# Transposed answers on the query side of a linear attention, beside a graph network's edge pass

## The chip, the cores and the metric

The kernel runs on one core of a Trainium2 chip. The metric is the device time of one execution in microseconds (us). The core's engines are TensorE (PE in the profile, its weight loads PEld), VectorE (DVE), ScalarE (ACT), GpSimd (POOL) and SyncE (SP), each with its own queue of instructions, in program order; they meet at semaphores.

## What is computed

A layer of a graph transformer on 3125 nodes of 256 features: a graph attention over 103,125 edges, a mixing layer (attention by the second-order expansion of its kernel), and a mixture of eight experts. The change is in the mixing layer, whose reference is, shortened:

```python
q, k, v = (qkv[0], qkv[1], qkv[2])
v1 = concatenate([ones, v], axis=-1)                 # 33 columns a head, the first for the normaliser
qn = _normalize(q * scale) * (scale * temperature)
kn = _normalize(k) * scale
vN = v1 / N
kv_mod = einsum('bhni,bhnj,bhne->bhije', kn, kn, vN)
kv = einsum('bhnd,bhne->bhde', kn, vN)
vsum = sum(vN, axis=-2)
y = A * einsum('bhni,bhnj,bhije->bhne', qn, qn, kv_mod) + scale**2 * Bc * einsum('bhnd,bhde->bhne', qn, kv) + scale**4 * Cc * vsum
y_norm, y = (y[..., :1], y[..., 1:])
y = y / y_norm
out = transpose(y).reshape(B, N, H * D)
return out @ Wproj.T + bproj
```

There are 8 heads of 32 dimensions. The features of a query are the squares of its 496 pair sums, in 4 blocks of 124.

## The kernel before

The program has stages: projections (`stage_project`), the edge pass together with the mixing layer (`stage_edges_and_mix`), a merge of the edge parts, a graph feed-forward stage and the experts. The change is in the second.

The edge pass has 126 tiles. For each, GpSimd gathers eight blocks of rows into a ring of four tiles (L681), waiting for the slot's readers; TensorE spreads the queries (L1061) and finds the next tiles' places (L1053 to L1055); VectorE multiplies and adds up (L751, L758, two halves each), weighs half of the slots (L779) and folds the weighted values (L787 and on); ScalarE takes the exponentials and weighs the other four slots (L985).

Into each tile's four quarters (`c` 0 to 3) one step of the mixing layer is woven, by hand, on each engine: `micro_steps(n, c)` names it. There are 26 units of 9 steps for the keys, 10 steps that make the coefficients, then 26 units of 9 steps for the queries (a unit is 125 nodes; unit u's sums run while unit u+1 is prepared), then a short end.

A query unit goes so. Steps 0 to 7: TensorE makes the pair sums of head k (`q_first`, L1143, bf16, 96 rows, weights 124 columns, 125 streamed), ScalarE squares them into `phi_q` (L1020). One step later `q_last` adds the head's sums: for each of the 4 blocks, the features are the weights (125 columns) and the head's accumulated `g_acc` (33 columns) is streamed (L1160), f32, which the trace shows as two passes each. Ahead of them, in step 1, come the constant (L1150: a row of ones as weights, 264 columns streamed) and the linear and diagonal parts (L1154: `qT` as weights, `coef` streamed, 132 columns). All of this collects in `bank_g`, with the 125 nodes on the partitions and 8 x 33 columns. After step 8 VectorE takes the reciprocal of the 8 normalisers (L901), in the next unit's step 0 it divides (`divide`, L867, 125 x 256), TensorE turns the answers (`turn_y`, L1176), ScalarE copies them to `yT` (L1029), and in step 1 TensorE projects them (`project`, L1134). VectorE adds the bias (L873) and the input (L878).

The coefficients are made once (`coef`, L1113, L1121 on TensorE; L854 to L863 on VectorE). SP's queue loads blocks (L690, L691), query windows (L696) and x. The key side has its own sums (L1097) and twice a unit a projection of a later unit (`late`, L1068, 512 and 256 columns).

## Time and profile before

| what | us |
|---|---|
| median of 3 runs | 3091.39 (3080.82 to 3113.91) |
| profiled execution | 3064.15 |
| its span in the trace | 3062.1 |
| TensorE busy | 2241.1 (73%) |
| its weight loads | 1837.0 (60%) |
| VectorE busy | 1865.0 (61%) |
| ScalarE busy | 1237.5 (40%) |
| GpSimd busy | 1324.3 (43%) |
| granted TensorE clock, mean over the span | 0.672 of 2.4 GHz |

The profiled execution is shorter than each of the three runs shown, so differences are worked out against it and carried to the median. The busy time of a matmul in the profile is modelled at its end and overlaps the next one's, so where passes run in a row, the time of the row is read, not the mean of one. Idle time is put down to the event that ended it; "remote" is an event that the profile names no instruction for.

### The profile page before, as it was taken

To read this page: it belongs to the slowest core of one execution; us is meant where nothing else is said; L and a number is where in the kernel's file an instruction comes from. 1 tells how busy PE (TensorE), PEld (TensorE's weight loads), DVE (VectorE), ACT (ScalarE), POOL (GpSimd) and SP (SyncE) were. 2 spreads that over 40 slices of the span, in tenths; PEclk is the share of its full clock that TensorE was granted. 3 is DMA by queue.
4 is the path that set the end of the run, shared out by engine and by line. 5 is a ranking of instruction groups with operands and counts; after the bars stand their busy time and mean duration, and the time that the engine had idled before them with its cause. 6 is when DMAs were issued, how large, how long until landed. Compare 5 with 4: busy or idle time off the path is not lost. (4 is left out here: it accounts for less than half of the span.)

```text
span 3062.1 us, 40390 instructions
## 1 busy us (share of the span) xinstructions
PE 2241.1 (73%) x10491; PEld 1837.0 (60%) x10491; DVE 1865.0 (61%) x4255; ACT 1237.5 (40%) x3985; POOL 1324.3 (43%) x1283
## 2 busy tenths in 40 slices
PE   4727787777877777877778878236679913999996
PEld 2316566565655666776667767222368813888885
DVE  5538787787787776767666767863369951112111
ACT  0115454454454444554444554456645401222221
POOL 0046665565656656556455656625400034222222
PEclk8855655565565555555555555559789956999998
DMA  5355555555555656556455655634340033666664
GB/s 134 130 151 167 169 169 146 161 169 160 164 163 165 186 152 184 160 161 175 140 162 151 181 158 171 195 85 119 103 181 0 1 125 105 200 195 185 196 194 123
DMA packets 258974, 462.38 MB, mean 151 GB/s; under 512 B 49923, under 2 KB 178199, under 8 KB 258721
## 3 DMA queue, kind: packets, MB, share of 16 engines
q0 software_dynamic: 96256, 279.21, 32.5%
q1 hardware_dynamic: 130315, 151.11, 15.9%
q10 hardware_dynamic: 32214, 29.97, 3.2%
q8 instruction: 67, 1.10, 0.1%
q14 instruction: 122, 1.00, 0.1%
HBM read 401.92 MB, written 61.40 MB: 151 GB/s over the span
## 5 line engine op out<-in xcount | busy, mean ns | idle before, releaser
L681 POOL DMA_INDIRECT ring<-kv_tab,idx x1008 | 1067.6, 1059 | 895.2 <-ACT val L985 426.2
L985 ACT ACTIVATE val<-ring,val 128x64 f32<-128x64 f32 x2016 | 532.9, 339 | 58.8 <-DVE part L798 39.0
L1061 PE MATMUL q_ps<-q_win,spread 128*128 128x256 f32 x252 | 144.8, 677 | 221.1 <-DVE prod L751 176.6
L751 DVE TENSOR_TENSOR prod<-ring,q_ps 128x1024 f32<-128x1024 f32 x252 | 301.8, 1216 | 3.0 <-remote 3.0
L758 DVE TENSOR_REDUCE score<-prod 128x16 f32<-128x1024 f32 x252 | 301.3, 1214 | 0.1
L1942 POOL DMA_INDIRECT x_sum<-e_yw,to x64 | 99.7, 1558 | 379.5 <-DVE e_yw L1977 202.2
L787 DVE TENSOR_TENSOR val<-val 128x1040 f32<-128x1040 f32 x126 | 156.4, 1241 | 174.3 <-ACT val L985 167.0
L1994 ACT ACTIVATE e_hT<-e_h,small 128x256 f32<-128x256 f32 x256 | 107.7, 472 | 341.1 <-PE e_h L2021 341.1
L2021 PE MATMUL e_h<-e_xT,e_w 128*128 128x256 f32 x1024 | 228.5, 382 | 0.0
L1973 DVE TENSOR_TENSOR e_y<-e_yps,e_b 128x512 f32<-128x512 f32 x32 | 22.1, 692 | 337.9 <-PE e_yps L2037 337.9
L2037 PE MATMUL e_yps<-e_w,e_hT 128*128 128x256 f32 x1024 | 226.3, 379 | 0.9 <-issue 0.9
L1061 PEld LDWEIGHTS q_ps<-q_win,spread 128*128 128x128 f32 x252 | 64.1, 311 | 256.3 <-issue 255.6
L2037 PEld LDWEIGHTS e_yps<-e_w,e_hT 128*128 128x128 f32 x1024 | 194.5, 190 | 27.7 <-issue 1.3
L2021 PEld LDWEIGHTS e_h<-e_xT,e_w 128*128 128x128 f32 x1024 | 193.7, 192 | 25.8 <-issue 0.4
L1160 PEld LDWEIGHTS bank_g<-g_acc,xn_buf 124*125 124x125 f32 x800 | 180.7, 328 | 21.1 <-issue 14.3
L1097 PEld LDWEIGHTS bank_g<-v,phi 125*124 125x124 f32 x800 | 153.7, 285 | 65.3 <-issue 41.4
L1160 PE MATMUL bank_g<-g_acc,xn_buf 124*125 124x33 f32 x800 | 179.9, 389 | 14.7 <-issue 13.3
L1864 POOL DMA_INDIRECT x_rows<-rows,s_idx x50 | 60.6, 1211 | 289.9 <-DVE s_idx L1851 277.4
L1160 PEld LDWEIGHTS bank_g<-g_acc,phi 124*125 124x125 f32 x800 | 180.9, 329 | 8.2 <-issue 2.9
L1097 PE MATMUL bank_g<-v,phi 125*124 125x33 f32 x800 | 155.9, 354 | 39.1 <-issue 19.3
L1160 PE MATMUL bank_g<-g_acc,phi 124*125 124x33 f32 x800 | 178.6, 388 | 3.6 <-issue 2.2
L1143 PE MATMUL bank_f<-u_T,pair 96*124 96x125 bf16 x800 | 130.7, 317 | 68.0 <-ACT xn_buf L1011 55.6
(339 smaller groups left out, 4406.4 us busy)
## 6 DMA issues: line engine op xcount, KB each, us to landing
e_w<-L_ffn_W SPq DMA_DIRECT2D x64, 1024.0 KB, 5.1
parts<-part ACTq DMA_DIRECT2D x126, 130.0 KB
ring<-kv_tab,idx POOLq DMA_INDIRECT x1008
q_win<-q_tab SPq DMA_DIRECT2D x126, 128.0 KB
loaded<-parts SPq DMA_DIRECT2D x75, 130.0 KB, 2.1
loaded<-parts ACTq DMA_DIRECT2D x75, 130.0 KB, 2.1
x_rows<-g_ring SPq DMA_DIRECT2D x16, 516.0 KB
xr<-x_rows SPq DMA_DIRECT2D x32, 258.0 KB, 5.5
```

The source lines that it names most:

```text
L681: pool.indirect_dma_start(out=ring[:, n % RING, e, :], out_offset=None, in_=t.kv_tab, in_offset=bass.IndirectOffsetOnAxis(ap=idx[n % 6][:, ...
L751: dve.tensor_tensor(prod[half][:, :, :], ring[:, n % RING, at, 0:F], bcast(q_ps[:, 0:F].unsqueeze(1), 128, L // 2, F), ALU.mult).then_inc( ...
L758: dve.tensor_reduce(score[:, at, :], prod[half][:, :, :].rearrange("p s (h d) -> p s h d", h=HG), AX.X, ALU.add).then_inc(reduced, 1)
L787: dve.tensor_tensor(v[:, 0:4, :], v[:, 0:4, :], v[:, 4:8, :], ALU.add).then_inc(folding, 1)
L985: one = act.activation(val[n % 2][:, e, h, 0:DG], ring[:, n % RING, e, F + h * DG:F + (h + 1) * DG], ACT.Copy, scale=val[n % 2][:, e, h, D ...
L1061: pe.matmul(q_ps[:, 0:F], spread[n % 6][:, :], q_win[n % 3][:, :], start=True, stop=True).then_inc(q_ready, 1)
L1097: mm = pe.matmul(g_ps[h % 2][:, b, :], phi_k[h % 2][:, b * PB:(b + 1) * PB], v1[u % 2][:, h, :], start=True, stop=True)
L1143: mm = pe.matmul(qf_ps[k % 2][:, b, :], x.pair3[:, b * PB:(b + 1) * PB], q_.turned_parts[u % 2][:, k, 0:TP], start=True, stop=True)
L1160: mm = pe.matmul(y_ps[:, h, :], phi_q[h % 2][:, b, :], x.g_acc[:, h, b, :], start=False, stop=(b == NPB - 1), skip_group_check=True)
L1994: gelu = act.activation(hT[par][:, b, :], h_ps[:, b, :], ACT.Gelu, bias=small[par][:, b:b + 1])
L2021: mm = pe.matmul(h_ps[:, b, :], w1[par][:, k, b * 128:(b + 1) * 128], xT[par][:, k, :], start=(k == 0), stop=(k == FC - 1))
L2037: mm = pe.matmul(y_ps[:, half, 0:F], hT[par][:, b, half * 128:(half + 1) * 128], w2[par][:, b, :], start=(b == 0), stop=(b == HB - 1))
```

## The change

On the query side the operands trade places. The accumulated sums, 32 value columns of `g_acc`, are now the weights, and the features `phi_q` (125 nodes) are streamed; head h writes partitions 32 x (h mod 4) on of `y_ps`, so the answers come out transposed, values on the partitions and nodes in the free dimension. The normaliser, which is one column a head, is copied to 32 columns (`g_norm`) and a second matmul of the same size sums it into `norm_ps`, at partitions 32 x ((h + 2) mod 4), another group of the array's columns. `coef` becomes `coef_v` (values) and `coef_n` (normaliser, repeated), 128 columns of weights each, and `qT` is streamed. The constant, split into three bf16 rows of a 12-row weight by three copies, two subtractions and three transfers through the ScalarE queue, comes in with one bf16 matmul of 500 streamed columns. VectorE takes two reciprocals of 64 partitions x 250 elements, which also bring the normalisers to the partitions of their answers, and divides straight into `yT`. The turning of the answers on TensorE and its copy on ScalarE are gone.

```diff
-                    dve.tensor_scalar(x.slv_acc[0:1, 2, :, :], x.slv_acc[0:1, 2, :, :], SCALE ** 4, None, ALU.mult).then_inc(coef_ready, 1)
+                        for kind, (to, cols) in enumerate(((x.coef_v, slice(1, V1)), (x.coef_n, slice(0, 1)))):
...
+                            dve.scalar_tensor_tensor(to[at, 0, half, col, :], square, 0.5, m, ALU.mult, ALU.subtract)
+                            dve.tensor_scalar(to[at, 1, half, col, :], linear, SCALE ** 2, None, ALU.mult)
+                    last = x.slv_acc[0:1, 2, :, :].rearrange("p a (h e) -> p a h e", h=HM // 2)
+                    for half in range(2):
+                        dve.tensor_scalar(level[:, 0, half, :, :], last[:, half, :, 1:V1], SCALE ** 4, None, ALU.mult)
+                        for own in (0, 2):
+                            to = level[:, 1, half, 2 - own:4 - own, :]
+                            coef_order(dve.tensor_scalar(to, bcast(last[:, half, own:own + 2, 0:1], 1, 2, DM), SCALE ** 4, None, ALU.mult))
+                    for i in range(3):
+                        coef_order(dve.tensor_copy(level_row[i], level_flat))
+                        if i < 2:
+                            coef_order(dve.tensor_tensor(level_flat, level_flat, level_row[i], ALU.subtract))
+                    dve.sem_inc(level_split, 1)
+                    sums = x.g_acc[:, :, :, :].rearrange("p h b e -> p (h b) e")
+                    dve.tensor_copy(x.g_norm[:, :, :, :].rearrange("p h b e -> p (h b) e"), bcast(sums[:, :, 0:1], PB, HM * NPB, DM)
+                                    ).then_inc(coef_ready, 1)
...
             def divide(u):
-                dve.wait_ge(inv_ready, u + 1)
-                dve.tensor_tensor(y[u % 2].rearrange("p (h d) -> p h d", h=HM), y_ps[:, :, 1:V1],
-                                  bcast(inv[u % 2][:, :].unsqueeze(2), TP, HM, DM), ALU.mult).then_inc(y_ready, 1)
+                dve.wait_ge(inv_ready, 2 * u + 2)
+                dve.tensor_tensor(yT[u % 2], y_ps, inv[:, :, :], ALU.mult).then_inc(y_ready, 1)
...
-                        dve.reciprocal(inv[u % 2][:, :], y_ps[:, :, 0]).then_inc(inv_ready, 1)
+                        dve.reciprocal(inv[0:64, :, :], norm_ps[64:128, :, :]).then_inc(inv_ready, 1)
+                        dve.reciprocal(inv[64:128, :, :], norm_ps[0:64, :, :]).then_inc(inv_ready, 1)
...
+                        act.wait_ge(level_split, 1)
+                        for i in range(3):
+                            act.dma_start(x.level_3[4 * i:4 * i + 4, :], level_row[i].rearrange("p (j n) -> p j n", j=4)).then_inc(level_in, 16)
...
-                        act.wait_ge(yT_turned, of + 1)
-                        act.activation(yT[of % 2], yT_ps, ACT.Copy).then_inc(yT_ready, 1)
...
             def project(u):
-                pe.wait_ge(yT_ready, u + 1)
+                pe.wait_ge(y_ready, u + 1)
...
             def q_last(u, k):
                 if u >= 0 and k == 1:
                     wait(pe, y_ready, u)
-                    pe.matmul(flat, t.ones[0:1, 0:TP], x.slv_acc[0:1, 2, :, :].rearrange("p a e -> p (a e)"), start=True, stop=False,
-                              skip_group_check=True)
-                    for kind in range(2):
+                    pe.wait_ge(level_in, 3 * 16)
+                    pe.wait_ge(fixed, 2)
+                    pe.matmul(bank_g[:, 0:4 * TP], x.level_3[:, :], x.level_at[:, :], start=True, stop=False, skip_group_check=True)
+                    for to, coef in ((y_ps, x.coef_v), (norm_ps, x.coef_n)):
                         for half in range(2):
-                            pe.matmul(flat[:, half * HW:(half + 1) * HW], qT[u % 2][:, kind, half, :], x.coef[:, kind, half, :],
-                                      start=False, stop=False, skip_group_check=True)
+                            for kind in range(2):
+                                pe.matmul(to[:, half, :], coef[:, kind, half, :, :].rearrange("p h d -> p (h d)"), qT[u % 2][:, kind, half, :],
+                                          start=False, stop=False, skip_group_check=True)
                 if u >= 0 and k > 0:
                     h = k - 1
+                    at, beyond = (slice(32 * own, 32 * own + 32) for own in (h % 4, (h + 2) % 4))
                     pe.wait_ge(qphi_ready, u * HM + h + 1)
                     for b in range(NPB):
-                        mm = pe.matmul(y_ps[:, h, :], phi_q[h % 2][:, b, :], x.g_acc[:, h, b, :], start=False,
+                        pe.matmul(y_ps[at, h // 4, :], x.g_acc[:, h, b, 1:V1], phi_q[h % 2][:, b, :], start=False,
+                                  stop=(b == NPB - 1), skip_group_check=True)
+                        mm = pe.matmul(norm_ps[beyond, h // 4, :], x.g_norm[:, h, b, :], phi_q[h % 2][:, b, :], start=False,
                                        stop=(b == NPB - 1), skip_group_check=True)
...
-            def turn_y(u):
-                pe.wait_ge(y_ready, u + 1)
-                if u + 1 < NT:
-                    pe.wait_ge(qT_ready, u + 2)
-                for b in range(FC):
-                    mm = pe.transpose(yT_ps[:, b, :], y[u % 2][:, b * 128:(b + 1) * 128], t.ident[0:TP, 0:TP])
-                mm.then_inc(yT_turned, 1)
```

Beside this, SP loads 12 rows of a small identity at the start (three transfers behind the other constants, ahead of the fourth and later blocks), VectorE spreads them once to 500 columns, and GpSimd clears the two new coefficient tiles in place of the old one.

## Rows read from the trace of the kernel before

**Rows 1.** The page: granted TensorE clock in tenths, 40 slices of the span.

```profile
PEclk8855655565565555555555555559789956999998
```

**Rows 2.** Stretches: us; busy PE, PEld, DVE, ACT, POOL; PE clock, DMA share, GB/s.

```profile
200.00:1048.00 848.00, 645.12 (x2775) 497.42 (x2774) 660.28 (x1423) 409.00 (x1361) 498.46 (x468) 0.57 0.57 164
...
1100.00:1900.00 800.00, 631.84 (x3185) 575.54 (x3185) 561.61 (x1125) 389.11 (x1297) 456.23 (x433) 0.50 0.57 165
1930.00:1960.00 30.00, 5.69 (x19) 3.21 (x18) 29.22 (x53) 14.61 (x58) 22.25 (x22) 0.50 0.75 224
```

**Rows 3.** The same stretches, line 751 alone: VectorE's busy us (instructions), clock, DMA.

```profile
200.00:1048.00 848.00, 142.83 (x118) 0.57 0.57 164
...
1100.00:1900.00 800.00, 128.32 (x108) 0.50 0.57 165
1930.00:1960.00 30.00, 7.05 (x6) 0.50 0.75 224
```

**Rows 4.** Waits, 1100 to 1900 us: us in total, times, longest.

```profile
POOL ring L681 <- ACT val L985: 211.8, 42, 16.4
ACT phi L1020 <- PE bank_f L1143: 146.7, 45, 6.1
...
DVE val L787 <- ACT val L985: 104.4, 50, 4.5
...
PE bank_l L1176 <- DVE ksq L867: 46.1, 17, 6.5
```

**Rows 5.** Groups, 1100 to 1900 us: busy us, mean ns, idle before by releaser.

```profile
L873 DVE TENSOR_TENSOR xn_buf<-bank_o,proj_bias 125x256 f32<-125x256 f32 x23 | 9.8, 425 | 37.9 <-PE bank_o L1134 30.4 <-issue 7.5
...
L901 DVE RECIPROCAL y_inv<-bank_g 125x8 f32<-125x8 f32 x24 | 5.0, 208 | 89.1 <-remote 67.3 <-PE bank_g L1160 17.6 <-issue 3.9
```

**Rows 6.** Timeline of the query side: start us, us, what, count.

```profile
1499.89 0.63 PE L1176 MATMUL bank_l<-ident,ksq 125*128 125x125 f32 x2
...
1501.02 1.24 PE L1150 MATMUL bank_g<-slv_acc,ones 1*125 1x264 f32 x2
...
1501.84 0.27 SPq L690 DMA_DIRECT2D blocks<-t  x1
...
1502.19 2.12 PE L1154 MATMUL bank_g<-coef,xn_buf 128*125 128x132 f32 x8
...
1505.65 2.05 PE L1134 MATMUL bank_o<-wproj,xn_buf 128*125 128x256 f32 x4
...
1509.57 0.66 PE L1143 MATMUL bank_f<-u_T,pair 96*124 96x125 bf16 x4
...
1509.92 1.80 PEld L1160 LDWEIGHTS bank_g<-g_acc,phi 124*125 124x125 f32 x8
1510.03 1.84 PE L1160 MATMUL bank_g<-g_acc,phi 124*125 124x33 f32 x8
```

**Rows 7.** Timeline, coefficients' stretch: passes with 32 columns of weights.

```profile
1054.21 0.65 PE L1121 MATMUL bank_g<-g_acc,pairT 124*32 124x33 f32 x8
```

**Rows 8.** Timeline of TensorE on the key side, from line 1068 on.

```profile
401.25 3.22 PE L1068 MATMUL bank_l<-xn_buf,x_buf 128*125 128x512 f32 x4
...
405.13 0.95 PE L1097 MATMUL bank_g<-v,phi 125*124 125x33 f32 x8
...
421.87 1.86 PE L1097 MATMUL bank_g<-v,phi 125*124 125x33 f32 x8
```

**Rows 9.** The merge, line 1292 alone: us; busy PE, PEld; clock, DMA, GB/s.

```profile
2090.00:2158.00 68.00, 43.88 (x122) 19.25 (x121) 0.95 0.44 119
```

**Rows 10.** VectorE's short operations, 0 to 200 us: busy us, mean ns.

```profile
L274 DVE RECIPROCAL rstd<-std 125x25 f32<-125x25 f32 x1 | 0.3, 316 | 0.0
...
L183 DVE TENSOR_SCALAR tmp<-tmp 125x25 f32<-125x25 f32 x1 | 0.2, 180 | 0.0
```

**Rows 11.** The reciprocal of four elements, whole run, same view.

```profile
L1575 DVE RECIPROCAL den<-den 125x4 f32<-125x4 f32 x25 | 4.2, 166 | 0.2
```

**Rows 12.** VectorE, 1048 to 1100 us, same view: the coefficients.

```profile
L860 DVE SCALAR_TENSOR_TENSOR coef<-slv_acc,bank_g 32x33 f32<-32x33 f32 x8 | 1.5, 185 | 0.1
```

More of the change, by code:

```diff
@@ L634, in stage_edges_and_mix @@
         phi_q = [p[0:PB, :].rearrange("p (b n) -> p b n", b=NPB) for p in phi]
-        inv = [s.sb(f"y_inv{j}", [TP, HM]) for j in range(2)]
+        inv = s.sb("y_inv", [128, FC, TP])
         q_ps, find_ps = (s.ps(n, [128, 512]) for n in ("q_ps", "find_ps"))
@@ new lines, in coef @@
+                        for kind, (to, cols) in enumerate(((x.coef_v, slice(1, V1)), (x.coef_n, slice(0, 1)))):
+                            mine = slice(own * V1 + cols.start, own * V1 + cols.stop)
+                            square, linear, m = (x.slv_acc[at, 0, half, mine], x.slv_acc[at, 1, half, mine], m_ps[at, half, cols])
+                            if kind == 1:
+                                square, linear, m = (bcast(ap, DM, DM) for ap in (square, linear, m))
+                            col = (own + 2 * kind) % 4
+                            dve.scalar_tensor_tensor(to[at, 0, half, col, :], square, 0.5, m, ALU.mult, ALU.subtract)
+                            dve.tensor_scalar(to[at, 1, half, col, :], linear, SCALE ** 2, None, ALU.mult)
@@ L1020, in mix_first @@
                         act.activation(phi_q[k % 2], qf_ps[k % 2], ACT.Square).then_inc(qphi_ready, 1)
+                    elif kind == "q" and u < 0 and k == 8:
+                        act.wait_ge(level_split, 1)
+                        for i in range(3):
+                            act.dma_start(x.level_3[4 * i:4 * i + 4, :], level_row[i].rearrange("p (j n) -> p j n", j=4)).then_inc(level_in, 16)
             def mix_last(n, c):
@@ L1047, in _ @@
         def _(pe):
-            flat = bank_g[0:TP, 0:HM * V1]
             def find(n):
@@ L1124, in turn @@
             def turn(u):
-                wait(pe, yT_ready, u - 1)
                 for b in range(FC):
@@ L1193, in mix_last @@
                         q_last(u, k)
-                    elif kind == "end" and k == 0:
-                        turn_y(NT - 1)
                     elif kind == "end" and k == 1:
```

38 lines of the change are left out of this document (21 added, 17 removed).

## The prediction, made before the change was run

> **What bounds the kernel now.** I read the page first, then the stage by stretches, then the waits inside the stretch that the change touches. The page's row of granted clock [rows 1] cuts the run into parts: mixed in the key-side part, a flat 5 (half speed, 1.2 GHz) over the middle, and 8 to 9 at the end. The middle is the query side, where the changed matmuls run. The stretches [rows 2] say how loaded the engines are there: from 1100 to 1900 us TensorE is busy 631.84 of 800 us at a granted clock of 0.50, VectorE 561.61, ScalarE 389.11, GpSimd 456.23. VectorE's product of line 751 runs twice a tile, so its counts [rows 3] give the pace: 108 in 800 us is 54 tiles, 14.8 us a tile; on the key side 118 in 848 us, 14.4 us a tile. When the mixing work is over (1930 to 1960 us), 6 in 30 us give about 10 us a tile, and VectorE is busy 29.22 of 30 us: the tile work by itself is VectorE's. So the query side costs some 4.8 us a tile above the bare edge work, over 59 tiles or 25 units of 9 steps.
>
> None of the four engines is full there. They go round in a ring of waits [rows 4]: ScalarE waits 146.7 us for TensorE's features (line 1143) before it squares them, VectorE waits 104.4 us for ScalarE's weighted slots (line 787), 89.1 us for the end of a unit's sums (line 901) and 37.9 us for the projection (line 873) [rows 5], and GpSimd waits 211.8 us for a free slot of the gather's ring. VectorE's three waits add to 231.4 us, close to its idle 238.4 us. TensorE is the most loaded (79%) and stands behind most of these waits, ScalarE's included, so what TensorE's instructions cost is what the change can move.
>
> **The change, part by part. TensorE.** One step today is four bf16 matmuls of features in 0.66 us and eight passes (four f32 matmuls, two passes each) of sums in 1.84 us [rows 6]. A sums pass streams only 33 columns but loads 125 columns of weights, and the pair repeats each 0.21 us: the load is the bound. That a load's length follows its columns is shown by line 1121, with 32 columns of weights and 33 streamed: eight passes in 0.65 us [rows 7].
>
> After the change the weights have 32 columns and 125 are streamed. Four passes of 256 streamed columns take 2.05 us (line 1134) [rows 6]; less the tail that is 0.43 us each, so 125 columns cost 0.21 us at the same clock. There are now sixteen passes a step, eight for the answers and eight for the normalisers. If the two column groups overlap, one pair's second pass runs beside the next pair's first, and a step needs nine slots of 0.21, 1.9 us, against 1.84 now; if they don't, sixteen, 3.4 us. The trace has no pair of matmuls in different column groups next to each other, so both ends stay: +0 to +0.2 us a step, or +1.6 us.
>
> The constant is 1.24 us now (264 columns, two passes) [rows 6] and becomes one bf16 matmul of 500 columns: four times the 125 columns that line 1143 takes 0.11 us for, 0.43 us, so -0.8 us a unit. The coefficients are eight passes of 132 columns in 2.12 us now; sixteen of 125 columns come to 3.4 us, +1.3 us. The turning of the answers (line 1176, 0.63 us) goes, with TensorE's wait for VectorE's division before it, 46.1 us in 17 waits [rows 4]. The same order now waits one step later, at the first sums of the next unit and at the projection, when the division is done. ScalarE loses its copy of the turned answers and the wait for it. At an unchanged clock TensorE's balance is thus about +1.5 us a unit with overlap (-0.8, +1.3, -0.6, and 8 x 0.2) and about +13 us without.
>
> The Trainium skill ("TensorE: Matmul & The Clock Gate", Part 3) says that matmuls in distinct column groups run at the same time, and "TensorEngine Tiling (Array Packing)", Key Properties, that a change of tiling mode drains the engine; features and sums alternate here, so it would be paid twice a step. By the first the step is the 1.9 us, by the second alone it would be more than that; no row here shows either.
>
> **The clock.** What decides more is which matmuls run at 2.4 GHz. Rows show the half clock through the query side although TensorE is busy 79% of it, with 33-column passes. On the key side the clock is raised for a few microseconds once a unit: TensorE streams four 512-column passes (3.22 us, line 1068) and right behind them the same eight 33-column passes take 0.95 us; later, at the half clock, 1.86 [rows 8]. In the merge the clock is 0.95 over 68 us with TensorE busy only 43.88 us, in passes of 260 columns [rows 9]. [...] After the change each step streams 125 columns sixteen times, back to back. I expect the clock to be mostly 1.0 from 1100 to 1900 us. Then a step's TensorE work falls from 2.5 to about 1.3 us, and the waits for it shrink.
>
> **VectorE.** Here the change costs. The reciprocal of 125x8 (0.208 us, once a unit) [rows 5] becomes two of 64 partitions x 250 elements. The durations of reciprocals are 166 ns for 4 elements a partition and 316 ns for 25 [rows 10, 11], where another operation on 25 elements takes 180 ns: 7.1 ns an element between the two. At that slope 250 elements are 0.17 + 246 x 0.0071 = 1.9 us; I take 1.8 for the two points' own scatter, so the two are 3.6 and, less 0.2, +3.4 us a unit, 86 us over 25 units, on the engine that sets the bare pace. If instead an element cost about as in other operations, it would be +0.6 us a unit, 15 us in all; the slope between two reciprocals of this trace is nearer, so I take 86. The Trainium skill ("VectorE: DVE Perf Modes", the walkthrough of the 8-slice pipeline) says the reciprocal repeats its division step 8 times; as an estimate from that page's 0.96 GHz, 8.3 ns an element, the two would be 4.3 us and the 25 units some 16 us more than the slope gives. The division itself keeps 250 elements a partition.
>
> **Once.** The coefficients' block on VectorE grows by 16 small operations of about 0.19 us (line 860) [rows 12], 3 us; by the constant's split (6 small ones, three copies and two subtractions of 512 elements on one partition, at half of the 1.2 us that line 751 takes for 1024 elements [rows 3]), about 4 us; and by a spread copy of 1024 elements, another 1.2 us. That is some +8 us in a place where TensorE and the query units wait for it. Between nothing and 9 us I take 8. The three transfers of the split land while the first unit's features are made; if they were late, a few microseconds once. Three more transfers on SP's queue ahead of the first blocks, at 0.3 us an issue like line 690 [rows 6]: 0 to 2 us, and I take 0, for VectorE's start there waits for blocks anyway.
>
> **The sum.** In the 800 us, VectorE's idle time: of line 873's 37.9 us I take 30 away, of line 901's 89.1 the 21.8 that end with TensorE plus half of the 67.3 whose releaser isn't named, 55, and of line 787's 104.4, which is ScalarE late because its own inputs are late, 63. That is 148 us of 24 units, 155 for 25. Against it 86 and 8. Net -61 us: 3064.2 (the profiled execution, span 3062.1) becomes 3003, and on the median of the runs shown, 3091.4, it is 3030 us. If all 231 us went, the net would be -147 us, 2944 us; if none did, +94.
>
> **Rivals.** (1) Forecast: the clock rises, 3030 us, own range 2945 to 3060, chance 0.53. (2) The clock rises, but the gain is eaten: the two column groups take turns (a step's sums then cost at 2.4 GHz what they cost now, 1.7 us, and only the rest gets faster), or the eight waits at line 901 of up to 10 us don't depend on TensorE's speed. Half of the 155 us goes and 94 come: -61 + 78 = +17 at worst, about -10 in the middle, 3080 us; chance 0.20. (3) The other side, one mechanism: the clock stays at 1.2 GHz because only 32 columns of weights stand in each column group. No row has long streams over 32 columns of weights, so nothing excludes it. TensorE then gets +1.5 us a unit (38 us), VectorE +86 us, of which I let half hide in its idle 30%, and the dropped wait gives back 46: +36 and 8 once, 3135 us; chance 0.19. It decides from the point where the query side's clock is under about 0.6. (4) As (3), and the groups take turns: +13 us a unit, 333 us, some of it in TensorE's idle fifth; some +300 us, 3390; chance 0.08. Against (4) speaks that TensorE would stream nearly without pause, which came with the high clock [rows 8, 9].
>
> **The numbers.** Faster by over 1% is case 1, 0.53; within 1% is case 2, 0.20; slower by over 1% are cases 3 and 4, 0.27; 1% is about what a measurement of this kernel can tell from no change. The range 2945 to 3140 takes in cases 1, 2 and half of 3, about 0.82. With cases of both signs in it, case 1's own range stands above.
>
> **What would show it.** Granted clock in the query stretch: over 0.8 for cases 1 and 2, 0.5 for 3 and 4. Sixteen passes of line 1160's successor in about 1 us (overlap at 2.4 GHz), 1.9 (either one alone) or 3.4 (neither). Two reciprocals of 1.8 us. VectorE busy about 12 us a tile, and waits of lines 787, 873 and 901 well under 231 us. Line 751's count in 800 us over 112. The prediction is wrong if the clock stays low, if the reciprocals cost far from 1.8 us, or if VectorE's waits stay although TensorE is fast.

## The result, and the profile after

The changed kernel takes 3151.27 us (median of 10 runs, 3123.79 to 3162.67) against 3090.59 us for the kernel before, run beside it (10 runs, 3074.57 to 3116.38). The ratio is 1.018, with an interval (95%, as for every ratio below) of 1.0136 to 1.0223: slower by some 56 us (0.018 of 3091; the medians stand 61 apart), where 61 us less were forecast. Ratios leave out runs that lie more than 1.5% above the fastest of the same kernel, so they can differ a little from the quotient of the medians. The profiled execution has a span of 3137.2 us, against 3062.1.

Page of the changed kernel: busy time by engine, and the row of granted clock.

```profile
PE 2142.0 (68%) x12216; PEld 1661.8 (53%) x12216; DVE 1954.4 (62%) x4308; ACT 1222.2 (39%) x3960; POOL 1303.9 (42%) x1284
...
PEclk8855655655655567777777777557789965999998
```

The middle of the clock row is 7 where it was 5 [rows 1]: the clock rose. The stretches of the changed kernel show it in numbers (us; busy PE, PEld, DVE, ACT, POOL; clock, DMA share, GB/s):

```profile
200.00:1048.00 848.00, 638.43 (x2757) 492.47 (x2757) 654.65 (x1411) 402.78 (x1344) 490.74 (x465) 0.58 0.56 163
1100.00:1900.00 800.00, 492.05 (x4479) 373.13 (x4481) 602.17 (x1084) 354.88 (x1191) 406.95 (x402) 0.74 0.52 153
```

And for the score product alone (line 758, line 751 before), whose count gives the pace:

```profile
200.00:1048.00 848.00, 140.35 (x116) 0.58 0.56 163
1100.00:1900.00 800.00, 121.08 (x102) 0.74 0.52 153
```

Against [rows 2, 3]: on the key side 116 products instead of 118, nearly unchanged. On the query side TensorE is busy 492 us instead of 632, the clock is 0.74 instead of 0.50, and yet there are 102 products instead of 108, 51 tiles instead of 54: 15.7 us a tile instead of 14.8. VectorE is busy 602 us for 51 tiles, 11.8 us a tile instead of 10.4 (561.61 by 54), and idle 3.9 us a tile instead of 4.4. So VectorE's work grew by 1.4 us a tile and its waits shrank by only 0.5.

The waits of the changed kernel, 1100 to 1900 us (us in total, times, longest):

```profile
POOL ring L686 <- ACT val L1012: 234.2, 42, 12.3
...
ACT phi L1047 <- PE bank_f L1167: 112.6, 26, 8.1
...
PE bank_g L1176 <- DVE xn_buf L892: 96.1, 17, 10.3
...
DVE val L794 <- ACT val L1012: 55.9, 32, 6.2
```

Its groups of VectorE in the same stretch (busy us, mean ns, idle before by releaser):

```profile
L925 DVE RECIPROCAL y_inv<-bank_g 64x250 f32<-64x250 f32 x22 | 37.9, 1722 | 61.4 <-remote 34.5 <-PE bank_g L1189 26.7
L926 DVE RECIPROCAL y_inv<-bank_g 64x250 f32<-64x250 f32 x22 | 37.7, 1715 | 0.7
...
L897 DVE TENSOR_TENSOR xn_buf<-bank_o,proj_bias 125x256 f32<-125x256 f32 x21 | 8.9, 425 | 55.9 <-remote 29.5 <-PE bank_o L1158 24.7 <-issue 1.7
```

The three waits from which the prediction took 148 us, 231.4 us together before [rows 4, 5], are now 55.9 + 61.4 + 55.9 = 173.2. They gave 58 us, not 148, and part of the 58 is that fewer units fit into the stretch: 24 small reciprocals before, 22 pairs after, so 9.6 us a unit became 7.9. TensorE's wait for VectorE's division (46.1 us, [rows 4]) did not go: it stands at the constant now (line 1176) and is 96.1 us.

Timeline of the boundary between two units in the changed kernel (start us, us, what, count, idle before and releaser):

```profile
1146.32 0.41 DVE L892 TENSOR_TENSOR xn_buf<-bank_g,y_inv 128x250 f32<-128x250 f32 x1
...
1146.79 0.59 PE L1176 MATMUL bank_g<-level_at,level 12*128 12x500 bf16 x1 [7.56 <-DVE xn_buf L892]
...
1147.31 2.07 PE L1180 MATMUL bank_g<-xn_buf,coef_v 128*128 128x125 f32 x8
...
1149.17 1.91 PE L1180 MATMUL bank_g<-xn_buf,coef_n 128*128 128x125 f32 x8
...
1152.48 1.13 PE L1158 MATMUL bank_o<-wproj,xn_buf 128*125 128x256 f32 x4
...
1153.45 0.39 PE L1167 MATMUL bank_f<-u_T,pair 96*124 96x125 bf16 x4
...
1157.44 0.42 DVE L897 TENSOR_TENSOR xn_buf<-bank_o,proj_bias 125x256 f32<-125x256 f32 x1 [4.96 <-remote]
...
1158.19 0.59 ACT L1047 ACTIVATE phi<-bank_f 124x500 f32<-124x500 f32 x1 [9.81 <-remote]
```

TensorE stands still for 7.56 us until the division is done, then does the constant, sixteen coefficient passes (starts 0.21 us apart: the half clock, after the pause), the first sums, the projection, and only then the features for which ScalarE waits, 9.81 us in all. Behind ScalarE's square stand its weighted slots, and behind these VectorE's fold. The engines take turns here. Not every boundary is as long as this one: in the 800 us TensorE has 17 such waits for 22 units, 5.7 us each on average.

The sums themselves do what was hoped. Another step of the changed kernel, at the full clock:

```profile
1515.80 0.29 PE L1187 MATMUL bank_g<-xn_buf,g_acc 124*32 124x125 f32 x1
1515.81 0.29 PE L1189 MATMUL bank_g<-xn_buf,g_norm 124*32 124x125 f32 x1
1515.93 0.27 PE L1187 MATMUL bank_g<-xn_buf,g_acc 124*32 124x125 f32 x1
1515.94 0.27 PE L1189 MATMUL bank_g<-xn_buf,g_norm 124*32 124x125 f32 x1
```

A value pass and its normaliser pass in the other column group start 10 ns apart, and the next pair follows 0.11 us later: eight slots, some 1.06 us a step from first start to last end, against 1.84 before [rows 6]. That is a step at the full clock. Over the whole changed kernel the value passes of a step start 0.143 us apart on average, since a third of them stand about 0.21 apart, against 0.199 before.

### The profile page after: what moved, and what is told of

Its sections match the earlier page's. It is cut to its first block and busy times, and to the rows that moved or that the text cites. A ratio compares the mean times of both kernels' runs of the same rounds, so it can differ in the third digit from the quotient of the medians.

```text
span 3137.2 us, 43877 instructions
## 1 busy us (share of the span) xinstructions
PE 2142.0 (68%) x12216; PEld 1661.8 (53%) x12216; DVE 1954.4 (62%) x4308; ACT 1222.2 (39%) x3960; POOL 1303.9 (42%) x1284
## 3 DMA queue, kind: packets, MB, share of 16 engines
q14 instruction: 123, 1.01, 0.1%
## 5 line engine op out<-in xcount | busy, mean ns | idle before, releaser
L686 POOL DMA_INDIRECT ring<-kv_tab,idx x1008 | 1047.3, 1039 | 987.6 <-ACT val L1012 457.9
L1086 PE MATMUL q_ps<-q_win,spread 128*128 128x256 f32 x252 | 124.6, 589 | 310.8 <-DVE prod L758 197.8
L1086 PEld LDWEIGHTS q_ps<-q_win,spread 128*128 128x128 f32 x252 | 55.5, 270 | 346.4 <-issue 345.1
L1122 PEld LDWEIGHTS bank_o<-v,xn_buf 125*124 125x124 f32 x800 | 166.7, 302 | 23.1 <-issue 13.6
L1122 PE MATMUL bank_o<-v,xn_buf 125*124 125x33 f32 x800 | 161.5, 363 | 13.0 <-issue 9.9
L1309 PE MATMUL step_ps<-scaled,hot 128*125 128x260 f32 x300 | 124.9, 535 | 43.9 <-ACT hot L1331 21.8
L1187 PE MATMUL bank_g<-xn_buf,g_acc 124*32 124x125 f32 x800 | 130.3, 310 | 34.1 <-issue 29.1
L786 DVE TENSOR_TENSOR val<-ring,val 128x1024 f32<-128x1024 f32 x126 | 153.6, 1219 | 0.0
```

Source lines behind the costliest of these rows:

```text
L686: pool.indirect_dma_start(out=ring[:, n % RING, e, :], out_offset=None, in_=t.kv_tab, in_offset=bass.IndirectOffsetOnAxis(ap=idx[n % 6][:, ...
L786: dve.tensor_tensor(val[n % 2][:, 0:L // 2, :, 0:DG], ring[:, n % RING, 0:L // 2, F:2 * F].rearrange("p s (h d) -> p s h d", h=HG), bcast( ...
L1086: pe.matmul(q_ps[:, 0:F], spread[n % 6][:, :], q_win[n % 3][:, :], start=True, stop=True).then_inc(q_ready, 1)
L1122: mm = pe.matmul(g_ps[h % 2][:, b, :], phi_k[h % 2][:, b * PB:(b + 1) * PB], v1[u % 2][:, h, :], start=True, stop=True)
L1187: pe.matmul(y_ps[at, h // 4, :], x.g_acc[:, h, b, 1:V1], phi_q[h % 2][:, b, :], start=False, stop=(b == NPB - 1), skip_group_check=True)
L1309: pe.matmul(step_ps[n % 3][:, 0:FD], hot[n % 4][:, :], scaled[n % 3][:, :], start=True, stop=True).then_inc(step_ready, 1)
```

## The experiments

Two theories. In the first, a unit of the query side is a round of hand-overs (TensorE's sums, VectorE's reciprocals and division, TensorE's constant, coefficients and features, ScalarE's squares and slots, VectorE's fold), and a microsecond counts where it stands in the chain at the boundary. In the second, VectorE's work alone sets the pace. All ratios are to the kernel before, run beside the version on the same chip. Four chips were used, and the kernel before has a median of its own on each: 3099.39 us (the first four versions below), 3062.35 (the first four of "Taking the round apart"), 3093.82 (the reciprocals back on VectorE, the loosened version without three of four blocks, the early copies out of PSUM) and 3040.36 (the versions without coefficients or without the inverse, and the changed kernel without three of four blocks). Versions from different chips are compared by their ratios, and where an expectation names a time in us for a version of the changed kernel, the ratio times 3091 is what to hold against it. "Pace" is the number of score products in the 800 us from 1100 to 1900 us: 108 before, 102 after. It is of one profiled execution and comes from a different chip each time, so it is a rough guide.

### What the reciprocals cost

Copies in place of the two reciprocals (the normalised values are then not computed):

```diff
-dve.reciprocal(inv[0:64, :, :], norm_ps[64:128, :, :]).then_inc(inv_ready, 1)
-dve.reciprocal(inv[64:128, :, :], norm_ps[0:64, :, :]).then_inc(inv_ready, 1)
+dve.tensor_copy(inv[0:64, :, :], norm_ps[64:128, :, :]).then_inc(inv_ready, 1)
+dve.tensor_copy(inv[64:128, :, :], norm_ps[0:64, :, :]).then_inc(inv_ready, 1)
```

> The changed kernel with its two reciprocals of 64x250 replaced by plain copies of the same operands (so the answers are not divided by their normalisers). Theory A, the reciprocals on VectorE are what the change costs (1.72 us each in the changed kernel's trace, 25 pairs): the copies take some 0.4 us, 2.6 us a unit go, 65 to 85 us in all, and the kernel comes out level with the one before or up to 25 us under it, ratio 0.99 to 1.00. Rival B, the cost is the round of waits between the engines (TensorE's first sums behind the division, the clock that falls in that pause), whatever VectorE does there: at most 30 us go, ratio 1.01.

Measured: 3121.02 us, ratio 1.0105 (1.0034 to 1.0175), pace 104. Groups of the version with copies, 1100 to 1900 us:

```profile
L925 DVE COPY y_inv<-bank_g 64x250 f32<-64x250 f32 x22 | 9.2, 420 | 62.8 <-remote 33.2 <-PE bank_g L1189 29.3
L926 DVE COPY y_inv<-bank_g 64x250 f32<-64x250 f32 x22 | 9.1, 412 | 0.7
```

1722 and 1715 ns became 420 and 412: 2.6 us a unit, 65 us over 25 units, and 0.0075 of 3091 us, 23 us, came back, about a third. The intervals of the two ratios overlap, so it may be anything from nothing to some 49 us; the 65 to 85 us of theory A are excluded, and rival B fits. And with hardly any of their cost left, the change is still slower than before by 1% (0.3 to 1.8%). So the reciprocals' own time on VectorE is not the whole answer: TensorE's faster work gave nothing that can be seen.

The kernel before, with two such reciprocals added ahead of its own:

```diff
+dve.reciprocal(more_inv[0:64, :], bank_g[0:64, 0:FC * TP])
+dve.reciprocal(more_inv[64:TP, :], bank_g[64:TP, 0:FC * TP])
 dve.reciprocal(inv[u % 2][:, :], y_ps[:, :, 0]).then_inc(inv_ready, 1)
```

> The kernel before plus two reciprocals, of 64 and of 61 partitions x 250 elements, of the same bank at the same place of VectorE's order (their result is not used). The cost of the reciprocals by itself, with TensorE unchanged. Theory A: 3.4 us a unit in full, +60 to +85 us, ratio 1.02 to 1.027. Rival B: VectorE is idle 30% of this stretch and they hide in it: under +30 us.

Measured: 3172.82 us, ratio 1.029 (1.0207 to 1.0372), pace 100. That is 90 us (64 to 115) for 86 us of instructions (1713 and 1724 ns, 25 times), a little over theory A: in the kernel before, work at this place is paid in full, and no idle time hides it. The price holds more than VectorE's own time. The waits of this version, 1100 to 1900 us:

```profile
PE bank_l L1179 <- DVE ksq L868: 103.0, 20, 9.3
```

TensorE's wait for the division is 103.0 us here and was 46.1 [rows 4], in a kernel in which nothing but the two reciprocals was added.

### What TensorE's time is worth

The kernel before, leaving out three of the four blocks of the query side's sums:

```diff
-                    for b in range(NPB):
+                    for b in range(1):
                         mm = pe.matmul(y_ps[:, h, :], phi_q[h % 2][:, b, :], x.g_acc[:, h, b, :], start=False,
-                                       stop=(b == NPB - 1), skip_group_check=True)
+                                       stop=True, skip_group_check=True)
```

> The kernel before with only one of four blocks of the query side's sums (three quarters of the feature sums are left out), so that a step's sums cost TensorE about 0.5 us instead of 1.84, 32 us... in words: 8 steps x 1.3 us x 25 units = 270 us less TensorE work. If TensorE's time sets the pace, as the prediction had it: -120 us or more, ratio 0.96 or less. If the pace is set by the order in which the engines wait for each other: -60 us or less, ratio 0.98 or more.

Measured: 3017.47 us, ratio 0.9778 (0.9697 to 0.986), pace 118. The stretch 1100 to 1900 us of this version:

```profile
1100.00:1900.00 800.00, 409.51 (x2156) 335.40 (x2156) 611.86 (x1235) 413.76 (x1399) 493.83 (x469) 0.55 0.61 178
```

Six of eight passes of 0.21 us, by 8 steps, by 25 units, are 252 us of TensorE. 69 us (43 to 94) came back: 0.27 us for each us, with 0.17 and 0.37 at the ends of the interval. The result lies between the two theories (0.96 or less, 0.98 or more), at the second. That is the number the prediction lacked. TensorE was the busiest engine and stood behind most waits, and still about three quarters of what was taken off it brought nothing.

The changed kernel, leaving out the normaliser sums (line 1189):

```diff
-                        mm = pe.matmul(norm_ps[beyond, h // 4, :], x.g_norm[:, h, b, :], phi_q[h % 2][:, b, :], start=False,
-                                       stop=(b == NPB - 1), skip_group_check=True)
```

> The changed kernel without the second set of sums (the normalisers miss the feature sums). If the two column groups overlap, as the starts 10 ns apart in its trace suggest, nothing changes, within 10 us. If the second set costs TensorE time, 25 x 8 x 0.85 us = 170 us of TensorE work go, and 30 us or more of the time. A clock that is granted for the streams could also fall: then the share of full clock drops below the 0.74 of the query stretch, and the time rises.

Measured: 3163.26 us, ratio 1.0244 (1.0173 to 1.0316), pace 100, clock 0.73. The intervals of this and of the changed kernel overlap. Nothing was gained by leaving out half of the sixteen passes, and the value passes that are left start 0.143 us apart on average, as they do with the normaliser passes between them: in the other column group those are free.

The changed kernel, leaving out three of four blocks of values and normalisers:

```diff
-                    for b in range(NPB):
+                    for b in (NPB - 1,):
                         pe.matmul(y_ps[at, h // 4, :], x.g_acc[:, h, b, 1:V1], phi_q[h % 2][:, b, :], start=False,
```

> The changed kernel that leaves out three of four blocks of the query side's value and normaliser sums, with one bank and the reciprocals on VectorE as in the change. TensorE loses 24 by 8 by 0.64 = 123 us. Theory A (what the loop does between two units counts and not TensorE's length inside a unit): under 15 us less, ratio 1.013 to 1.018. Theory B (a quarter of TensorE's time): 30 us, ratio 1.008.

Measured: 3008.73 us, ratio 0.9888 (0.9845 to 0.993), pace 118. Six of eight slots of 0.107 us, by 8, by 25, are 128 us, and 0.029 of 3091, 90 us (71 to 109), came back: 0.70, with 0.56 and 0.85 at the ends of the interval. With the mean slot of 0.143 us it is 172 us and a price of 0.53. Both expectations missed, by much. The stretch 1100 to 1900 us:

```profile
1100.00:1900.00 800.00, 418.51 (x2606) 281.18 (x2606) 681.79 (x1218) 400.76 (x1353) 476.46 (x463) 0.61 0.61 176
```

The clock fell from 0.74 to 0.61 and the kernel got faster all the same, as it got slower when the clock rose. VectorE is busy 682 of 800 us here. In the changed kernel as it stands TensorE's time does count; that its longer chain at the boundary is the reason wasn't tested. A price per microsecond holds for the kernel in which it was measured, not for the next one.

### The constant and the coefficients

The changed kernel without the coefficient products (left out, the constant stays):

```diff
-                        for half in range(2):
+                        for half in range(0):
```

> The changed kernel that leaves out the unit's coefficient products (16 passes of TensorE, 3.98 us at half clock where the records stand, with completions up to 3.8 us later than the records have them), only the constant stays. Theory A (this block, which the change doubled from 8 to 16 passes and which stands alone between the division of one unit and the first sums of the next, is what took the gain): 24 units by 3.98 to 7.8 us, at least half of it back, 50 to 120 us less than the changed kernel, ratio 0.98 to 1.00. Theory B (TensorE's time counts by a quarter wherever it stands): 24 by 3.98 by 0.25 = 24 us, ratio 1.010.

Measured: 3075.63 us, ratio 1.0127 (1.0078 to 1.0177), pace 106: 0.5% or 16 us for a block of 3.77 us by 25 (1147.31 to 1151.08 in the timeline above; the two rows' 2.07 and 1.91 overlap by 0.2), some 94 us of TensorE. The intervals of the two ratios overlap, so the size is uncertain; but the 50 to 120 us of the first theory are excluded. The waits of this version, 1100 to 1900 us:

```profile
PE bank_g L1176 <- DVE xn_buf L892: 96.4, 15, 10.1
...
ACT phi L1047 <- PE bank_f L1167: 78.5, 21, 6.1
```

ScalarE's wait for the features shrank from 112.6 to 78.5 us, but TensorE's wait for the division is where it was, 96.4 us, and VectorE's wait for ScalarE's slots, 55.9 us, is 96.7 in this version: part of what one wait lost another gained.

The kernel before without its coefficient products:

```diff
-                        for half in range(2):
+                        for half in range(0):
                             pe.matmul(flat[:, half * HW:(half + 1) * HW], qT[u % 2][:, kind, half, :], x.coef[:, kind, half, :],
```

> The kernel before without its four coefficient products of a unit (8 passes, 2.12 us by the records). Theory A: 24 units by 2.12 to 4 us, at least half back, 25 to 80 us, ratio 0.975 to 0.992. Theory B: a quarter of 51 us, 13 us, ratio 0.996.

Measured: 3016.99 us, ratio 0.9926 (0.9897 to 0.9956), pace 112: 22 us for 53 us of passes (2.12 by 25), 0.42 for each us (0.25 to 0.6 by the interval), between the theories' 25 and 13 us, and not clear of either.

### Taking the round apart

A second bank for the sums, so that a unit's first sums need not wait for the division of the unit before:

```diff
-                    wait(pe, y_ready, u)
+                    wait(pe, y_ready, u - 1)
...
-                    pe.matmul(bank_g[:, 0:4 * TP], x.level_3[:, :], x.level_at[:, :], start=True, stop=False, skip_group_check=True)
+                    pe.matmul(y_bank[u % 2][:, 0:4 * TP], x.level_3[:, :], x.level_at[:, :], start=True, stop=False, skip_group_check=True)
```

> The changed kernel with a second bank for the value and normaliser sums (units alternate), the output rows moved to a third bank: TensorE's first sums of a unit no longer wait for VectorE's division of the unit before. Theory A (the lockstep round: TensorE's waits for the division, 88 us in the 800 us of the query stretch, and the fall of the clock behind them set the pace): the query stage shrinks by 30 to 60 us, the whole to 3090 to 3120 us. Theory B (VectorE's own work, with 3.4 us of reciprocals a unit, sets the pace and the wait of TensorE is only where the slack shows): no change within 10 us, 3141 to 3161 us, and TensorE's wait moves to the score product.

Measured: 3090.58 us, ratio 1.0132 (1.0048 to 1.0217), pace 106. On the scale of 3091 us that is 3131, some 15 us under the changed kernel's 3147: between the two theories, and the step from 1.018 taken alone is inside the intervals. The output rows share the bank of the turned queries in this version, which brings TensorE a new wait for the addition of the bias.

The inverse on ScalarE instead of VectorE:

```diff
-dve.reciprocal(inv[0:64, :, :], norm_ps[64:128, :, :]).then_inc(inv_ready, 1)
-dve.reciprocal(inv[64:128, :, :], norm_ps[0:64, :, :]).then_inc(inv_ready, 1)
+act.activation(logs[:, :, :], norm_ps, ACT.Ln).then_inc(logs_ready, 1)
+act.wait_ge(logs_ready, u + 1)
+act.activation(inv[0:64, :, :], logs[64:128, :, :], ACT.Exp, scale=-1.0).then_inc(inv_ready, 1)
+act.activation(inv[64:128, :, :], logs[0:64, :, :], ACT.Exp, scale=-1.0).then_inc(inv_ready, 1)
```

> The changed kernel with the two reciprocals taken from VectorE and the normalisers inverted on ScalarE as the exponential of minus the logarithm, three instructions a unit, still ahead of the division. Theory A (a round of waits sets the pace): the division comes no earlier, ScalarE's exponentials and squares stand behind its wait for the sums, so 3150 to 3180 us. Theory B (VectorE's busy time counts): 3.4 us a unit off VectorE over 48 units of which the run with copies showed that about 0.6 us a unit comes back: 3110 to 3135 us.

Measured: 3089.21 us, ratio 1.0122 (1.0034 to 1.0211), pace 107. That is 3129 us on the scale of 3091, as the second theory had it (3110 to 3135), though taken alone this step too is inside the intervals. The first theory had a loss here and missed: the three instructions take 0.38 + 0.41 + 0.41 us instead of 3.44, so the division need not come later for them.

Both edits together:

> Both edits together: a second bank for the sums, and the inverse on ScalarE. Theory A: with the wait for the division gone, TensorE no longer stops at a unit's end, so the inverse's latency is hidden, 3050 to 3090 us. Theory B: as the version with the inverse on ScalarE alone, 3110 to 3135 us.

Measured: 3069.24 us, ratio 1.0027 (0.9988 to 1.0066), pace 108. Together they give 1.5% against the changed kernel, and now the intervals are well apart. On the scale of 3091 it is 3099 us, between the two expectations.

Both, and the constant and coefficients one step earlier, where TensorE has the features behind it:

```diff
-                if u >= 0 and k == 1:
+                if u >= 0 and k == 0:
                     wait(pe, y_ready, u - 1)
```

> As the version with both edits, and the constant and the four coefficient products of a unit issued one step earlier, ahead of the unit's first sums and after its first features, where TensorE otherwise waits. Theory A (these 4.6 us a unit, run at half clock after an idle stretch, delay ScalarE's squares and with them VectorE's fold): 10 to 30 us less than the version with both edits. Theory B: the same within 10 us, since TensorE has idle time enough at either place.

Measured: 3051.25 us, ratio 0.9983 (0.9949 to 1.0017), pace 111. The earlier step adds 0.4% (14 us), inside the intervals. All three edits give 2.0% against the changed kernel and bring it level with the kernel before; better than before it isn't, by this measurement. Its waits, 1100 to 1900 us:

```profile
DVE val L796 <- ACT val L1012: 155.4, 53, 6.4
...
PE q_ps L1093 <- DVE prod L760: 94.1, 35, 4.2
...
ACT phi L1047 <- remote: 41.7, 8, 13.2
```

TensorE's wait for the division is gone, and other waits took its place: VectorE waits 155 us for ScalarE's slots instead of 55.9.

The same with the reciprocals back on VectorE (the edits of the second bank and of the earlier step, without the one on ScalarE). Below, the "loosened version" is the one with all three edits.

> The changed kernel with the second bank for the sums and with the constant and coefficient products one step earlier, but the two reciprocals on VectorE as in the change. Theory A (the waits of the round TensorE to VectorE and back set the pace, the reciprocals cost only as a link of it): 0 to 10 us over the version with both edits and the inverse on ScalarE, ratio to before 0.998 to 1.002. Theory B (VectorE's time is paid in full wherever it stands, 3.44 us by 24 units = 83 us): some 60 to 80 us over it, ratio 1.018 to 1.025. Between them, as the copies bought 30 of 134 us of VectorE time: about 20 us.

Measured: 3109.61 us, ratio 1.0078 (1.0045 to 1.0111), pace 104. The inverse's place is worth 0.95%, 29 us (15 to 44), against 86 us of VectorE time, and the intervals are apart: nearest to the value of about 20 us between the theories. VectorE's time is paid by about a third here, as with the copies in the changed kernel, and was paid in full in the kernel before. Why the prices differ is not shown.

The loosened version without any inverse (ones in its place, so the values are not normalised):

```diff
-                        act.activation(logs[:, :, :], norm_two[u % 2], ACT.Ln).then_inc(logs_ready, 1)
-                        act.wait_ge(logs_ready, u + 1)
-                        act.activation(inv[0:64, :, :], logs[64:128, :, :], ACT.Exp, scale=-1.0).then_inc(inv_ready, 1)
-                        act.activation(inv[64:128, :, :], logs[0:64, :, :], ACT.Exp, scale=-1.0).then_inc(inv_ready, 1)
...
+            dve.memset(inv[:, :, :], 1.0).then_inc(inv_ready, 1)
```

> The version with two banks and early coefficients that leaves out the inverse altogether (the values are multiplied by ones). It bounds what any placement of the inverse could give. Against the version with reciprocals on VectorE (ratio 1.0078) and the one with the inverse on ScalarE (0.998): if the inverse is hidden on ScalarE, 0.996 to 1.000; if its three instructions still delay ScalarE's squares, 0.985 to 0.992.

Measured: 3027.08 us, ratio 0.9959 (0.9928 to 0.9989), pace 114. That is 0.24% under the version with the inverse on ScalarE, and 0.7% at most by the intervals: little is left for a better home of the inverse, and the loss that the second expectation had, at 0.985 to 0.992, is excluded.

The loosened version without three of four blocks of sums (the same cut as above):

> The version with two banks, early coefficients and the inverse on ScalarE, that leaves out three of the four blocks of the query side's value and normaliser sums (their results are then not the reference's). If TensorE's time counts once the round of waits is broken: 24 units by 8 steps by 12 of 16 passes (at 0.107 us for two of them) are 123 us of TensorE, all of it comes back, ratio 0.96. If it counts as it did in the kernel before (a quarter of what was taken): 30 us, ratio 0.988. If TensorE's speed is worth nothing: within 8 us of the full version, ratio 0.998.

Measured: 3063.62 us, ratio 0.9896 (0.986 to 0.9931), pace 112. 27 us (12 to 42) for 128, 0.21 for each us, where the same cut gave 0.70 in the changed kernel. Both end at 0.989, so in these two the costs don't add: with the sums cut, loosening the round brought nothing more. It is no floor for the kernel as such, since the kernel before ends at 0.978 with the same cut.

### A link that proved to be none

In the loosened version the features wait for ScalarE's copies out of PSUM (line 1038), some 36 us in the stretch. Issued at the head of ScalarE's step instead of its tail:

```diff
-                elif u + 1 < NT and k == 8:
-                    unit.act_turn_out(act, u + 1)
+                    if kind in "kq" and k == 8:
+                        turn_out(q_ if kind == "q" else k_, u)
```

> The version with two banks, early coefficients and the inverse on ScalarE, in which ScalarE copies the next unit's turned rows out of PSUM at the head of its step (ahead of the exponentials of that step) instead of at its tail, on the key side and on the query side. Theory A (each link of the round that is late stops all engines): the features wait 40 us for that copy in the query stretch and as much on the key side, so 30 to 60 us less, ratio 0.98 to 0.99. Theory B (VectorE's own time sets the pace): no change, 0.998.

Measured: 3080.97 us, ratio 0.9979 (0.9938 to 1.002), no change. The features' wait for the copy is 24.6 us in this version, so only a third of it went. And in the kernel before:

> The kernel before with that one edit: ScalarE copies the next unit's turned rows out of PSUM at the head of its step instead of at its tail. Theory A: 20 to 50 us less than before, ratio 0.984 to 0.994. Theory B: no change, 1.0.

Measured: 3098.69 us, ratio 1.0055 (1.001 to 1.01): half a per cent slower, if anything. A wait that the trace puts down to one instruction need not be one that can be had back.

## Why the prediction was wrong, point by point

**The column groups** were right: the groups overlap, and sixteen passes take about 1.06 us at the full clock (about 1 us was named as the sign of it). Leaving out half of them gained nothing. The Trainium skill ("TensorEngine Tiling (Array Packing)", Key Properties) has a change of tiling mode drain the engine. Here, from the start of a step's last sums to that of the next features 0.20 us pass (1516.58 to 1516.78) where the sums' own slots are 0.11 apart: the change costs a tenth of a microsecond. In the other direction, over all steps, the first sums start 0.15 us after the last features where features start 0.057 apart, another tenth. In the kernel before, where the weights' shape doesn't change so, neither gap is there: 0.11 us at the half clock, as between features, and 0.21, as between sums. So the two changes cost some 0.18 us a step, 36 us of TensorE in all. The trace agrees with a drain, and the prediction's sum had nothing for it.

**The clock** was right in direction and too high in size: 0.74 from 1100 to 1900 us, where over 0.8 was expected. Where it is low is visible at the boundary: behind the pause of 7.56 us the constant and the coefficients run at the half clock (0.59 us, and 3.77 for both lots, where 0.43 and 3.4 were said), and the constant does in every one of the 25 units (duration min/median/max in ns, first and last start):

```profile
L1176 PE MATMUL bank_g<-level_at,level x25: 592/594/596, 1109.7 to 1965.2; 12*128 12x500 bf16 x25
```

The prediction's argument against rival 4, that the high clock came with streaming nearly without pause, misreads [rows 9]: TensorE is busy 43.88 of 68 us there. Rival 3, the clock stays, fell, though its 3135 us is nearest to what was measured.

**The reciprocals** were right: 1.72 us each against 1.8 in the prediction. The 86 us charged for them is also what such instructions cost in the kernel before, 90 us; in the changed kernel, taking 65 us of them away returned about 23. Here the Trainium skill ("VectorE: DVE Perf Modes", the walkthrough of the 8-slice pipeline) was set against the slope of two rows: 8.3 ns an element as an estimate from the page, 7.1 from the rows; the run shows 6.9 (1722 ns by 250 elements), so the slope was the better.

**The dropped wait** was wrong. The prediction dropped TensorE's 46.1 us wait for the division with the turning of the answers, and said that the same order waits one step later, "when the division is done". It isn't: VectorE's two reciprocals stand ahead of the division, and the wait is 96.1 us. The sum priced the reciprocals as time on VectorE alone, and forgot that TensorE stands behind the division and ScalarE behind TensorE. The added reciprocals in the kernel before show the same: 46.1 us became 103.0.

**Once.** The coefficients' block and its copies were charged with 8 us. The first constant of the query side starts at 1109.7 us instead of 1099.5, 10 us later, so the term was about right.

**The waits of VectorE** are the step that failed. The sum took 148 us (155 over 25 units) out of 231.4, because TensorE's steps would be half as long. They gave 58, or 44 over 25 units when counted by the unit. "VectorE's waits stay although TensorE is fast" was one of the prediction's own signs of being wrong. No step of the sum asked how much of a microsecond saved on TensorE reaches the kernel's time. The kernel before, with 252 us less of TensorE's work, shows it: 0.27 us for each us (0.17 to 0.37).

With the prices measured on the kernel before, the sum can be done again. By single passes: sums shorter by 8 passes by (0.21 - 0.107) us by 8 steps by 25 units, 165 us by 0.27, -45; turning of answers, 0.63 by 25 by 0.27, -4; constant and coefficients, 4.29 us for the row (1146.79 to 1151.08) against 3.29 (1501.02 to 1504.31), 1.0 us by 25 by 0.42, +11; reciprocals +90; once, +8. Together +60. It takes the full clock for every sum, which is too much (0.143 us a slot on average, not 0.107), and leaves out what the features and the projection gained. By the stretches, with neither fault: TensorE's busy time fell from 11.7 to 9.6 us a tile, 121 us over 59 tiles, by 0.27, -33; +90; +8; together +65. Measured are 56 (42 to 69). That both meet it so well is partly luck, since each price has an error of a third or so, and prices from the changed kernel would be others (0.70 for the sums, a third for the reciprocals). They show that no hidden cost is needed to explain the result: a large cost at full price, and a gain at a quarter.

**Rival 2** had the right mechanism (the clock rises and the gain is eaten) and the wrong bound: half of the 155 us was the least that it let through, +17 at worst. Let all of it go and the prediction's own terms give +94 (its "if none did"); the result lies between.

**What stays open.** Part of the idle time has the releaser "remote". In the boundary above, the projection's last pass ends at 1153.61 by the record, and the addition that waits for it starts at 1157.44; the features end at 1153.84, and ScalarE's square starts at 1158.19. Such late hand-overs occur in both kernels (67.3 us at line 901 before, [rows 5]; 34.5 and 29.5 us here), and in the version with three edits up to 13.2 us. The ends of matmuls are modelled in the trace, so TensorE may really be at work for longer than it shows there, or the signal may be late; no run told the two apart. Nor is it known why two versions of the changed kernel end at 0.989 with the sums cut and the kernel before at 0.978, nor why a reciprocal is paid in full in one kernel and by a third in another.

## What to carry to other kernels

Being the busiest engine with the most waiters does not make an engine the bound: before counting on its speed-up, cut its work in a kernel whose results don't matter, and read the exchange rate (here 0.27). A long instruction between a sum and the buffer that it frees holds up more than its own engine: here TensorE's wait for the division rose from 46.1 to 103.0 us by two added reciprocals. A second bank, an inverse on the engine with the shorter instructions (0.95%, the one of the three edits that is clear of noise by itself) and work moved to where another engine's results are awaited anyway took back together what the change had lost. And measured prices are local: the same cut of the sums was worth 0.70 us for each us in the changed kernel, and 0.27 and 0.21, which can't be told apart, in the kernel before and in the loosened version.

## What the runs showed of the hardware

Two f32 matmuls in different column groups (32 columns of weights each, 125 streamed) start 10 ns apart and share each slot of 0.107 us at the full clock; a change between them and the bf16 features with 124 columns of weights costs about 0.1 us each way (0.20 us between the starts against 0.11 one way, 0.15 against 0.057 the other). A reciprocal of 250 elements a partition takes about 1720 ns on VectorE and does not depend on whether 61 or 64 partitions are read (1724 and 1713 ns); a copy of the same shape takes 420 ns. On ScalarE a logarithm of 128 partitions x 250 elements takes 380 ns and an exponential of 64 x 250 takes 410 ns. The clock was given back within a run of passes: from 1513.04 us on in the changed kernel pairs start 0.21 us apart for four slots and 0.11 us after that, behind the coefficients, which still ran at the half clock.
